# Both halves of each row group back to back; selection, column stage and coefficients behind them; selected taps in the coefficients' bank

## The chip, the core and the metric

The kernel runs on one core of a Trainium2 chip. The metric is the device time of one execution in microseconds. The kernel before took 151.24 us, the median of three runs (150.46 to 151.96).

## What is computed

Two layers in a row on `x` of 8 images, 32 channels, 128 x 128, float32. The first is a dynamic 3 x 3 filter: the mean of each channel gives nine taps for each of 8 groups (a small matrix product, a batch norm, a tanh), and the image is filtered with them. The second takes a Hartley transform, keeps 20 x 20 modes, mixes the channels there, transforms back, and blurs along all four axes, the images' among them.

```python
pooled = x.mean(axis=(2, 3))
lf = jnp.tanh(((pooled @ conv_w.T) - bn_mean) * (bn_gamma / jnp.sqrt(bn_var + BN_EPS)) + bn_beta)
low_part = jnp.sum(xu * lf, axis=3)              # xu: the 9 shifted copies of x, reflected at the border
out_low = (low_part * (inside_all + 1.0) - inside_all * gap) * lamb_l
x = out_low + x * (lamb_h + 1.0)
x_ht = dht_2d(x)                                  # second layer
out_ht = zeros.at[:, :, :M1, :M2].set(compl_mul2d(x_ht[:, :, :M1, :M2], w1))
y = gaussian_smoothing_4d(dht_2d(out_ht) / (H * W))
return y * mask
```

Only 20 x 20 modes of the filtered image are needed, so the kernel never forms it. It transforms each input image, and multiplies the modes by coefficients that follow from the taps; borders are corrected by extra row and column terms.

## The kernel before

Each engine has its own instruction list, written out by hand in program order; semaphores tie them together.

**The image loop** (to about 84 us) runs over n = 0 to 7. `x` comes in through a ring of three images, each in two halves (`hs` 0 and 1), by loads on SP's queue; a load of image n waits until stage 1 of image n - 3 has read that half (`s1_done`).

- PE, `stage1(n, hs, r)` (L370): the row transform; a half is done by r = 0 and r = 1, which accumulate in banks 2 hs and 2 hs + 1. `stage2(n)` (L388): the column transform, 64 matmuls into banks 4 and 5. `logits(n)` (L398): the tap products of image n. `select(n)` (L403): spreads the taps of image n over the partitions, into 32 columns of bank 5. `coefficients(n)` (L414, L418): from those, the mode coefficients into bank 6 and the border coefficients into bank 7.
- DVE, `turn_rows(n, hs)` (L688): moves a half of stage 1 to SBUF, transposed. `turn_columns(n)` (L695): the same for stage 2, into `data`. `products(n)` (L703 to L713): modes times coefficients, columns' borders. `total(n)` (L726): adds the terms of image n into `xht`.
- ACT, `spread_taps(n)` (L582, L585): tanh and scaling of the taps. `keep_kb(n)` (L589): copies the selected taps from PSUM to SBUF (`kb`). `keep_row_coef(n)` (L595): copies the row coefficients for POOL.
- POOL, in this order for each n: `border_rows(n)` (L840 to L853), which waits for the row coefficients; for n = 0 a memset of `rows` (L892); for n < 5 `blur(n)` (L868, L870), the blur over images, which waits for `total(n)`; for n = 5 `planes()` (L878); for n = 5 and 6 `raw_planes(n)` (L884 to L886).

PE's order in the loop is: half 0 r = 0, `select(n-2)`, half 0 r = 1, `coefficients(n-2)`, `stage2(n-1)`, half 1, `logits(n-1)`. DVE's is: `turn_rows(n, 0)`, `products(n-2)`, `turn_columns(n-1)`, `total(n-2)`, `turn_rows(n, 1)`. For n < 2 there is no `select`, no `coefficients`, no `products`. Behind the loop the last images are finished, with dummy matmuls (`keep_busy`, L359) between the steps; in that part `select(7)` waits for tanh, which ACT runs behind its first copy of POOL's planes.

**The mix** (L464) follows from about 84 us: it needs all images, since the blur runs over them. After it the inverse transforms and the stores of the output (16.8 MB) run to the end.

Of the kernel before, what the change touches and what calls it, by code (L numbers as in the profile page):

```python
# [7 lines left out]
N, C, H = 8, 32, 128  # L8
# [37 lines left out]
O_SEL = O_M3 + C  # L46
# [166 lines left out]
def hartley_conv_kernel(nc, x, lt_in, t2_in, coef_in, basis_in, inv_in, tap_in, params, conv_wt, mix_w, out):  # L213
# [4 lines left out]
    HC = C // 2  # L218

    def view(ap, *dims):  # L220
        return bass.AP(tensor=ap.tensor, offset=ap.offset, ap=[ap.ap[0], *[list(d) for d in dims]])

    ctx = ExitStack()
    with ctx:
# [13 lines left out]
        k_tap = sb("k_tap", [NLOG, NTAP])  # L238
# [9 lines left out]
        taps_by_c = sb("taps_by_c", [NLOG, C])  # L248
# [37 lines left out]
        out_done = [sem(f"out_done{i}") for i in range(2)]  # L286

        B_S2, B_COEF = 4, 6
        LOGIT, SELECT, QFN = 16, 16, 256
        B_TURN, B_T, B_F, B_MIX = 1, 3, (5, 6, 7), 4  # L290

        def inv(offset, *dims):
# [61 lines left out]
        def _(pe):  # L354
# [6 lines left out]
            def stage1(n, hs, r):  # L361
                u = n % RING
                if r == 0:
                    pe.wait_ge(x_here[u][hs], 32 * (n // RING) + 32)
                    if n >= 1:
                        pe.wait_ge(y_done, 2 * n - 1 + hs)
                for m in range(2):
                    for g in range(2):
                        k = 8 * m + 4 * hs
                        last = mm(ps[64 * m:64 * m + 64, 2 * hs + g, :], k_lt[64 * g:64 * g + 64, 64 * r:64 * r + 64],  # L370
                                  x_ring[64 * g:64 * g + 64, u, k:k + 4, r, :], start=(r == 0), stop=(r == 1))
                if r == 1:
                    last.then_inc(s1_done, 1)

            def stage2(n):
                u = n % 2
                if n == 0:
                    pe.wait_ge(t2_here, 16)
                pe.wait_ge(y_done, 2 * n + 2)
                if n >= 1:  # L380
                    pe.wait_ge(d_done, n)
                    pe.wait_ge(kb_done, n)
                for s in range(S):
                    for wb in range(4):
                        for ipar in range(2):
                            for m in range(2):
                                at = 16 * ipar + 8 * s
                                last = mm(view(ps[64 * ipar:64 * ipar + 64, B_S2 + m, 8 * s:8 * s + 1], (32, HC), (1, 8)),  # L388
                                          k_t2[64 * m:64 * m + 64, wb, s, :],
                                          y_sb[64 * m:64 * m + 64, u, wb, :, at:at + 8],  # L390
                                          start=(wb == 0), stop=(wb == 3))
                last.then_inc(s2_done, 1)
# [7 lines left out]

            def select(n):
                pe.wait_ge(taps_done, n + 1)
                mm(view(ps[:, B_S2 + 1, SELECT:SELECT + 1], (32, 2), (1, HC)), k_tap[:, O_SEL:], taps_by_c[:, :],  # L403
                   start=True, stop=True).then_inc(sel_done, 1)

            def coefficients(n):
# [17 lines left out]
            pe.wait_ge(lt_here, 16)  # L424
            for n in range(N):
                stage1(n, 0, 0)
                if n >= 2:
                    select(n - 2)
                stage1(n, 0, 1)
                if n >= 2:  # L430
                    coefficients(n - 2)
                if n >= 1:
                    stage2(n - 1)
                stage1(n, 1, 0)
                stage1(n, 1, 1)
                if n >= 1:
                    logits(n - 1)
# [139 lines left out]
        @block.scalar  # L577
        def _(act):
            def spread_taps(n):
                act.wait_ge(logit_done, n + 1)  # L580
                act.wait_ge(tanh_done, n + 1)
                nc.scalar.activation(tanh_sb[0:NTG, :], ps[0:NTG, B_S2, LOGIT:LOGIT + 1], ACT.Tanh,  # L582
                                     bias=bn[0:NTG, 1:2], scale=bn[0:NTG, 0:1]).then_inc(tanh_done, 1)
                act.wait_ge(tanh_done, n + 2)
                nc.scalar.mul(taps_by_c[:, :], spreads[:, :], tanh_sb[:, 0:1]).then_inc(taps_done, 1)  # L585

            def keep_kb(n):
                act.wait_ge(sel_done, n + 1)
                nc.scalar.copy(kb[:, :], view(ps[:, B_S2 + 1, SELECT:SELECT + 1], (32, 2), (1, HC))).then_inc(kb_done, 1)  # L589

            def keep_row_coef(n):
                act.wait_ge(coef_done, n + 1)
                if n >= 1:
                    act.wait_ge(row_step, 3 * n - 2)
                nc.scalar.copy(row_coef[:, :], ps[:, B_COEF + 1, NCOL:NCOL + NROW]).then_inc(row_coef_done, 1)  # L595

            act.wait_ge(setup, 1)
            nc.scalar.activation(bn[:, 3:4], bn[:, 2:3], ACT.Sqrt).then_inc(root_done, 1)
            nc.scalar.activation(bn[:, 7:8], bn[:, 2:3], ACT.Tanh)
            act.wait_ge(taps_here, 48)  # L600
            nc.scalar.copy(tanh_sb[:, :], k_tap[:, O_ONE:O_ONE + 1]).then_inc(tanh_done, 1)
            act.wait_ge(spreads_done, 2)
            for n in range(1, N + 1):
                if n >= 2:
                    keep_kb(n - 2)
                    keep_row_coef(n - 2)
                if n == N:
                    act.wait_ge(eo_done, 3)
                    act.wait_ge(zeroed, 2)
                    place_blurred(nc.scalar.copy, 0)  # L610
                spread_taps(n - 1)
            keep_kb(N - 1)
            place_blurred(nc.scalar.copy, 1)
            keep_row_coef(N - 1)
            place_blurred(nc.scalar.copy, 2).then_inc(placed_act, 1)
            for i, classes in enumerate((range(4), range(2), range(2))):
                act.wait_ge(raw_done, 3 * i + 3)
                for cl in classes:
                    last = place_raw(nc.scalar.copy, i, cl)
                last.then_inc(placed_act, 1)  # L620

            for i in range(2):
                act.wait_ge(mix_done, 2 * i + 1)
                unmix(nc.scalar.copy, i, 0).then_inc(mixed_act, 1)

            def modes_step(n, u):
                act.wait_ge(turned, n + 1)
                if n >= 2:
                    act.wait_ge(t_done, n * 2 - 2)
                place_modes(nc.scalar.copy, 0, n).then_inc(modes_act, 1)  # L630

            def cols_step(n, u):
                act.wait_ge(t_done, n * 2 + 1)
                nc.scalar.copy(cols[:, u, 0:6, :], ps[:, B_T, 0:6 * NW]).then_inc(cols_act, 1)

            def rows_step(n, chunks):
                if n >= 2 and chunks[0] < 3:
                    act.wait_ge(out_done[n % 2], n // 2 * 48)
                for k in chunks:
                    act.wait_ge(f_done, n * 6 + k + 1)  # L640
                    place_rows(nc.scalar.copy, k, n % 2).then_inc(rows_act, 1)

            modes_step(0, 0)
            cols_step(0, 0)
            modes_step(1, 1)
            for n in range(N):
                rows_step(n, (0, 2))
                if n + 1 < N:
                    cols_step(n + 1, (n + 1) % 2)
                if n + 2 < N:  # L650
                    modes_step(n + 2, n % 2)
                rows_step(n, (4,))

        @block.vector
        def _(dve):
# [28 lines left out]
            def turn_rows(n, hs):  # L684
                dve.wait_ge(s1_done, 2 * n + hs + 1)
                if n >= 2:
                    dve.wait_ge(s2_done, n - 1)
                nc.vector.transpose(view(y_sb[:, n % 2, 0, 8 * hs, 0:1], (KINDS, 8), (KINDS * HC, 4), (1, 32)),  # L688
                                    view(ps[:, 2 * hs, 0:1], (1, 1024))).then_inc(y_done, 1)

            def turn_columns(n):
                dve.wait_ge(s2_done, n + 1)
                if n >= 2:
                    dve.wait_ge(row_step, 3 * (n - 2) + 1)
                nc.vector.transpose(data[:, n % 2, :, :].rearrange("p a k -> p (a k)"),  # L695
                                    view(ps[:, B_S2, 0:1], (1, SLOTS), (32, C))).then_inc(d_done, 1)
# [47 lines left out]
            setup_taps()  # L744
            for n in range(1, N):
                turn_rows(n, 0)
                if n >= 2:
                    products(n - 2)
                turn_columns(n - 1)
                if 2 <= n < N - 1:  # L750
                    total(n - 2)
                turn_rows(n, 1)
            total(N - 3)
            turn_columns(N - 1)
            products(N - 2)
# [193 lines left out]
```

## Time and profile before

| | us (share) |
|---|---|
| runs (median, lowest, highest) | 151.24, 150.46, 151.96 |
| the profiled execution's own time | 152.74 |
| its span, first to last instruction | 150.9 |
| PE busy | 125.7 (83%) |
| DVE busy | 79.8 (53%) |
| POOL busy | 55.3 (37%) |
| ACT busy | 40.3 (27%) |
| mean granted TensorE clock | 0.965 |
| chain of waits, share of the span | PE 28%, POOL 27%, DVE 13%, SP's queue 9%, DMA 9%, no wait seen 8%, ACT 1% |

The span is that of one execution; 1.84 us lie around it. A busy share says how much work an engine has, not whether the end waits for it. That is read from the chain of waits, which follows the last instruction back from releaser to releaser. DMA is near full rate to about 60 us (the loads), nearly idle to 94, and busy again to the end (the stores).

### The profile page before, as it was taken

What the parts mean: (1) busy time and instruction counts of PE and PEld (TensorE: products, weight loads), DVE (VectorE), ACT (ScalarE), POOL (GpSimd) and SP (SyncE); (2) the same over time, 40 slices, a digit from 0 to 9 for tenths busy, and PEclk for the clock granted to TensorE, in tenths of its full rate; (3) what the DMA queues carried; (4) which work ended last, traced back from release to release, by engine and by line L of the source; (5) the groups of instructions that cost most, each with busy time, mean ns of one, the idle gap of its engine ahead of it and who ended that gap; (6) DMA issues with size and microseconds to landing.
All of it is one profiled execution on the core that took longest, in us unless ns stands there. A gap on an engine that the chain in (4) does not pass through costs nothing.

```text
span 150.9 us, 5209 instructions
## 1 busy us (share of the span) xinstructions
PE 125.7 (83%) x2308; PEld 71.9 (48%) x2308; DVE 79.8 (53%) x162; ACT 40.3 (27%) x92; POOL 55.3 (37%) x75
## 2 busy tenths in 40 slices
PE   6496558999999999999899797798797987999500
PEld 5132412655463626257567796465463654654200
DVE  0014840856497969595678114664846748444400
ACT  3000410011112020202599311343242423432300
POOL 8980000399876969699974000000000000000000
PEclk9999997589999999999999999999999999999995
DMA  3999999999999998000000000066998989999994
GB/s 99 358 359 321 295 347 362 348 349 372 371 363 380 351 351 273 11 2 4 0 2 0 4 4 4 4 213 242 312 365 300 384 300 329 350 376 380 386 386 158
DMA packets 34839, 37.04 MB, mean 245 GB/s; under 512 B 1162, under 2 KB 34260, under 8 KB 34816
## 3 DMA queue, kind: packets, MB, share of 16 engines
q1 hardware_dynamic: 34816, 36.70, 72.5%
q8 instruction: 18, 0.29, 0.8%
q14 instruction: 5, 0.04, 0.1%
HBM read 19.92 MB, written 16.78 MB: 243 GB/s over the span
## 4 chain that ended last, share of the span: by engine, by line
PE 28%; POOL 27%; DVE 13%; SPq 9%; DMA 9%; issue 8%; ACT 1%; POOLq 0%; DVEq 0%
PE ps L524 11%; POOL acc L870 5%; DMA x_ring<-x 5%; POOL rows L892 5%; SPq L315 5%; PE ps L464 4%; POOL spread L868 4%; PE ps L485 4%; DVE mixed L789 4%; PE ps L505 4%; DMA out<-rows 4%; DVE xht L726 4%; POOL row_prod L840 3%; POOL eo L878 2%; DVE rows L552 2%
## 5 line engine op out<-in xcount | busy, mean ns | idle before, releaser
L370 PE MATMUL ps<-x_ring,k_lt 64*64 64x512 f32 x256 | 34.7, 646 | 6.9 <-DMA x_ring<-x 6.9
L524 PE MATMUL ps<-cols,k_inv 128*64 128x330 f32 (+1 forms) x192 | 31.5, 466 | 4.5 <-DVE rows L552 4.0
L688 DVE STREAM_TRANSPOSE y_sb<-ps 128x1024 f32<-128x1024 f32 x16 | 19.5, 1241 | 18.2 <-PE ps L370 18.2
L524 PEld LDWEIGHTS ps<-cols,k_inv 128*64 128x64 f32 x192 | 13.3, 136 | 18.3 <-issue 11.8
L552 DVE COPY rows<-ps 128x330 f32<-128x330 f32 (+1 forms) x24 | 12.1, 522 | 12.1 <-PE ps L524 10.6
L388 PEld LDWEIGHTS ps<-y_sb,k_t 64*64 64x64 f32 x512 | 15.5, 143 | 5.0 <-DVE y_sb L688 2.7
L388 PE MATMUL ps<-y_sb,k_t 64*64 64x128 f32 x512 | 17.2, 288 | 0.4 <-ACT kb L589 0.4
L552 ACT COPY rows<-ps 128x330 f32<-128x330 f32 (+1 forms) x24 | 11.0, 462 | 23.7 <-PE ps L524 21.9
L370 PEld LDWEIGHTS ps<-x_ring,k_lt 64*64 64x64 f32 x256 | 8.7, 141 | 16.5 <-issue 9.1
L359 PE MATMUL ps<-idle 128*128 128x256 f32 x52 | 14.6, 431 | 1.2 <-DVE idle L657 1.2
L359 PEld LDWEIGHTS ps<-idle 128*128 128x128 f32 x52 | 10.5, 211 | 3.2 <-DVE idle L657 1.2
L726 DVE TENSOR_REDUCE xht<-terms 128x120 f32<-128x720 f32 x8 | 7.2, 898 | 8.8 <-issue 4.8
L840 POOL TENSOR_TENSOR row_prod<-data,row_coef 128x80 f32<-128x80 f32 x16 | 5.3, 353 | 17.7 <-ACT row_coef L595 17.7
L582 ACT ACTIVATE tanh_sb<-ps,bn 72x1 f32<-72x1 f32 x8 | 2.8, 348 | 26.4 <-PE ps L398 26.4
L801 DVE COPY cols<-ps 128x396 f32<-128x396 f32 x8 | 4.6, 571 | 7.4 <-PE ps L505 7.4
L870 POOL TENSOR_TENSOR acc<-acc,spread 128x960 f32<-128x960 f32 (+2 forms) x4 | 8.1, 2037 | 0.3
L485 PE MATMUL ps<-k_inv,mixed 96*32 96x48 f32 (+2 forms) x512 | 6.8, 202 | 1.6 <-issue 1.6
L505 PEld LDWEIGHTS ps<-k_inv,modes 64*64 64x64 f32 x384 | 6.3, 134 | 3.9 <-issue 3.9
L868 POOL TENSOR_TENSOR spread<-xht,k_inv 128x960 f32<-128x960 f32 (+2 forms) x4 | 6.6, 1640 | 4.3 <-DVE xht L726 4.3
L789 DVE SCALAR_TENSOR_TENSOR mixed<-mixed 96x256 f32<-96x256 f32 x18 | 7.6, 421 | 0.7
L464 PE MATMUL ps<-mixin,w_sb 128*32 128x88 f32 x240 | 6.7, 240 | 1.3 <-ACT mixin L574 1.2
L505 PE MATMUL ps<-k_inv,modes 64*64 64x66 f32 x384 | 7.4, 222 | 0.0
(70 smaller groups left out, 133.4 us busy)
## 6 DMA issues: line engine op xcount, KB each, us to landing
x_ring<-x SPq DMA_DIRECT2D x32, 512.0 KB, 8.7
out<-rows SPq DMA_DIRECT2D x16, 640.0 KB, 5.0
out<-rows SPq DMA_DIRECT2D x8, 768.0 KB, 6.2
w_sb<-mix_w SPq DMA_DIRECT2D x2, 960.0 KB, 10.1
k_inv<-inv SPq DMA_DIRECT2D x1, 386.0 KB, 8.6
k_t<-t SPq DMA_DIRECT2D x1, 256.0 KB, 7.2
k_basis<-basis SPq DMA_DIRECT2D x1, 240.0 KB
k_coef<-coef SPq DMA_DIRECT2D x4, 25.4 KB
```

Of the source, the lines that this page charges most:

```text
L359: mm(ps[:, 0, 0:256], idle[:, 0:128], idle[:, :], start=True, stop=True)
L370: last = mm(ps[64 * m:64 * m + 64, 2 * hs + g, :], k_lt[64 * g:64 * g + 64, 64 * r:64 * r + 64], x_ring[64 * g:64 * g + 64, u, k:k + 4, r, ...
L388: last = mm(view(ps[64 * ipar:64 * ipar + 64, B_S2 + m, 8 * s:8 * s + 1], (32, HC), (1, 8)), k_t2[64 * m:64 * m + 64, wb, s, :], y_sb[64 * ...
L464: last = mm(ps[q * C:(q + 1) * C, B_MIX + 2 * hi + bh, at:at + 8 * NCOLS], w_sb[:, s * GRP + grp, :], mixin[:, grp, 1 - s:3 - s, :, :], st ...
L485: last = mm(ps[32 * quad:32 * quad + 32, B_TURN + n % 2, slot * HC:slot * HC + size], mixed[:, j % 2, s, j // 2, n, :], view(k_inv[0:Q * C ...
L505: last = mm(ps[64 * kind:64 * kind + 64, B_T + half, t * NW:(t + 1) * NW], modes[part, u, first:first + 64], k_inv[part, at:at + NW], star ...
L524: last = mm(ps[64 * g:64 * g + 64, B_F[k % 3], 0:nt * NW], inv(O_LH + s * H + r * H // 2, (1, H // 2)), cols[:, u, 6 * g:6 * g + nt, :], s ...
L552: return copy(view(rows[:, u, s, r, 0:1], (3 * 2 * H, nt), (H - HALF, 2), (1, HALF)), view(ps[:, B_F[k % 3], 0:1], (NW, nt), (HALF, 2), (1 ...
L688: nc.vector.transpose(view(y_sb[:, n % 2, 0, 8 * hs, 0:1], (KINDS, 8), (KINDS * HC, 4), (1, 32)), view(ps[:, 2 * hs, 0:1], (1, 1024))).the ...
L726: tr(xht[:, n % 2, :], terms[:, n % 2, :, :], AX.X, ALU.add).then_inc(xht_done, 1)
L789: stt(there, more, float(weight[n, m]), there, op0=ALU.mult, op1=ALU.add).then_inc(shares_done, 1)
L870: tt(acc[:, lo:hi, :], acc[:, lo:hi, :], spread[:, lo:hi, :], ALU.add).then_inc(acc_done, 1)
```

## The change

PE does both parts of half 0 without a break, then `select(n-2)`, `stage2(n-1)` and `coefficients(n-2)` in this order. `select` writes columns 400 to 431 of bank 7 (where the border coefficients take columns 0 to 351) instead of bank 5, so it waits until the coefficients of the image before have been used, and stage 2 no longer waits for `kb_done`. On DVE `turn_columns(n-1)` comes ahead of `products(n-2)`, and `turn_rows(n, 1)` ahead of `total(n-2)`. The part behind the loop keeps its order.

```diff
-        LOGIT, SELECT, QFN = 16, 16, 256
+        LOGIT, SELECT, QFN = 16, 400, 256
...
                 if n >= 1:
                     pe.wait_ge(d_done, n)
-                    pe.wait_ge(kb_done, n)
+                    pe.wait_ge(taps_done, n)
...
             def select(n):
                 pe.wait_ge(taps_done, n + 1)
-                mm(view(ps[:, B_S2 + 1, SELECT:SELECT + 1], (32, 2), (1, HC)), k_tap[:, O_SEL:], taps_by_c[:, :],
+                if n >= 1:
+                    pe.wait_ge(terms_done, n)
+                    pe.wait_ge(row_coef_done, n)
+                mm(ps[:, B_COEF + 1, SELECT:SELECT + C], k_tap[:, O_SEL:], taps_by_c[:, :],
                    start=True, stop=True).then_inc(sel_done, 1)
...
             for n in range(N):
                 stage1(n, 0, 0)
+                stage1(n, 0, 1)
                 if n >= 2:
                     select(n - 2)
-                stage1(n, 0, 1)
+                if n >= 1:
+                    stage2(n - 1)
                 if n >= 2:
                     coefficients(n - 2)
-                if n >= 1:
-                    stage2(n - 1)
                 stage1(n, 1, 0)
                 stage1(n, 1, 1)
...
-                nc.scalar.copy(kb[:, :], view(ps[:, B_S2 + 1, SELECT:SELECT + 1], (32, 2), (1, HC))).then_inc(kb_done, 1)
+                nc.scalar.copy(kb[:, :], ps[:, B_COEF + 1, SELECT:SELECT + C]).then_inc(kb_done, 1)
...
             for n in range(1, N):
                 turn_rows(n, 0)
+                turn_columns(n - 1)
                 if n >= 2:
                     products(n - 2)
-                turn_columns(n - 1)
+                turn_rows(n, 1)
                 if 2 <= n < N - 1:
                     total(n - 2)
-                turn_rows(n, 1)
             total(N - 3)
```

## Rows read from the trace of the kernel before

**Rows 1.** The chain in order of time: start us, us, what.

```profile
28.17 0.30 ACT row_coef L595
...
38.86 0.63 POOL row_prod L840 x2
...
41.23 0.91 DVE xht L726
...
47.77 0.92 DVE xht L726
...
67.28 0.63 POOL row_prod L840 x2
...
83.97 3.50 PE ps L464 x126
```

**Rows 2.** Timeline of POOL, ACT: start, us, instruction xcount [idle before, releaser].

```profile
28.54 0.67 POOL L840 TENSOR_TENSOR row_prod<-data,row_coef 128x80 f32<-128x80 f32 x2 [17.72 <-ACT row_coef L595]
...
36.57 0.29 ACT L595 COPY row_coef<-ps 128x160 f32<-128x160 f32 x1 [1.61 <-PE ps L418]
...
46.88 0.80 POOL L853 TENSOR_TENSOR terms<-k_basis,row_fn 128x120 f32<-128x120 f32 x2
```

**Rows 3.** Timeline of PE, one image (n = 3) at full clock.

```profile
33.31 1.09 PE L370 MATMUL ps<-x_ring,k_lt 64*64 64x512 f32 x8
34.33 0.41 PE L403 MATMUL ps<-taps_by_c,k_tap 74*128 74x32 f32 x2
34.67 1.09 PE L370 MATMUL ps<-x_ring,k_lt 64*64 64x512 f32 x8
35.69 0.41 PE L414 MATMUL ps<-k_coef,kb 11*32 11x240 f32 x4
...
36.44 1.98 PE L388 MATMUL ps<-y_sb,k_t 64*64 64x128 f32 x64
38.23 1.90 PE L370 MATMUL ps<-x_ring,k_lt 64*64 64x512 f32 x16
40.06 0.28 PE L398 MATMUL ps<-data,conv_sb 32*72 32x1 f32 x2
40.28 1.09 PE L370 MATMUL ps<-x_ring,k_lt 64*64 64x512 f32 x8
```

**Rows 4.** Stretches of PE: from:to us, sum, PE busy, granted clock, DMA share, GB/s.

```profile
24.20:24.40 0.20, 0.20 (x5) 0.53 0.95 334
...
31.00:31.20 0.20, 0.20 (x16) 0.91 1.12 353
```

**Rows 5.** Timeline of PE from the start of image 2.

```profile
23.18 1.09 PE L370 MATMUL ps<-x_ring,k_lt 64*64 64x512 f32 x8 [1.92 <-DMA x_ring<-x]
24.20 0.64 PE L403 MATMUL ps<-taps_by_c,k_tap 74*128 74x32 f32 x2
24.76 1.99 PE L370 MATMUL ps<-x_ring,k_lt 64*64 64x512 f32 x8
26.68 0.62 PE L414 MATMUL ps<-k_coef,kb 11*32 11x240 f32 x4
...
28.03 3.42 PE L388 MATMUL ps<-y_sb,k_t 64*64 64x128 f32 x64
31.28 1.89 PE L370 MATMUL ps<-x_ring,k_lt 64*64 64x512 f32 x16
```

**Rows 6.** Timeline of DVE, round n = 3.

```profile
35.83 1.25 DVE L688 STREAM_TRANSPOSE y_sb<-ps 128x1024 f32<-128x1024 f32 x1 [1.33 <-PE ps L370]
37.00 0.56 DVE L703 TENSOR_TENSOR terms<-data,ps 128x240 f32<-128x240 f32 x1
...
38.66 0.69 DVE L695 STREAM_TRANSPOSE data<-ps 128x512 f32<-128x512 f32 x1
```

**Rows 7.** Timeline of PE in the tail.

```profile
75.29 0.41 PE L403 MATMUL ps<-taps_by_c,k_tap 74*128 74x32 f32 x2 [0.48 <-ACT taps_by_c L585]
...
77.32 5.45 PE L359 MATMUL ps<-idle 128*128 128x256 f32 x24
```

## The prediction

> **What bounds the kernel now.** I read the page's chain of waits first, because busy shares mix stages: its shares by engine are PE 28% and POOL 27% (the table above), POOL's almost all in one place. So I read the chain in order of time [rows 1]. From 28.17 to 83.97 us hardly anything but POOL and the DVE reduction `total` (L726) stands in it. That stretch begins with ACT's copy of the first row coefficients. Until then POOL had been idle for 17.72 us; its first `row_prod` starts at 28.54 [rows 2]. Behind it come the memset of `rows` and the first blur, so that the second `row_prod` starts at 38.86, 10.32 us later; four more rounds of `border_rows`, `total` and `blur` take 28.42 us, to 67.28, the first of them from `total` to `total` 47.77 - 41.23 = 6.54 [rows 1]. POOL releases `total` each time: its last step ends at 46.88 + 0.80 = 47.68, and `total` starts at 47.77 [rows 1, 2]. DVE is waiting there.
>
> PE's timeline of one image at full clock has no hole either: half 0 in two pieces of 1.02 (33.31 to 34.33, 34.67 to 35.69), `select` between them 0.34, `coefficients` 0.75, stage 2 1.79, half 1 unbroken 1.83, logits 0.22; 6.97 in all [rows 3]. Four such rounds are 27.88 us against POOL's 28.42. PE is nearly as slow as POOL, but ahead of it: the second copy of row coefficients is done at 36.57 + 0.29 = 36.86, and POOL comes to it at 38.86 [rows 1, 2]. Behind the image loop POOL's planes and its last `border_rows` lead to the mix at 83.97.
>
> The last view is the granted clock at the start of that chain: full until 24.20, 0.50 from there to 31.0, then full again [rows 4]. These are the two levels, 2.4 and 1.2 GHz. Shortly before the fall PE had stood idle for 1.92 us, for x [rows 5].
>
> **The change, part by part.**
>
> *Half 0 unbroken.* A half takes 1.83 us unbroken and 2 x 1.02 = 2.04 split [rows 3]. That saves 0.21 us of PE per image, for 6 images (n = 2 to 7) 1.3 us. I cost it at nothing on the path: PE's round becomes 1.83 + 0.34 + 1.79 + 0.75 + 1.83 + 0.22 = 6.76, while the end waits for POOL. The cover is POOL's backlog of 2.0 us; without it the gain would be these 1.3 us.
>
> *`coefficients` behind stage 2.* At full clock, from the start of half 0 to the start of `coefficients`: before 1.02 + 0.34 + 1.02 = 2.38 us, after 1.83 + 0.34 + 1.79 = 3.96 [rows 3]. So in each round the row coefficients come 1.58 us later. From image 1 on the backlog hides it: the second copy would be done at about 33.0 (start of that image) + 3.96 + 0.88 + 0.29 = 38.1, where 0.88 is 35.69 to 36.57, and POOL comes to it at 38.86 + 1.6 = 40.5. For image 0 nothing hides it: POOL sits idle, and the memset and the whole chain stand behind `border_rows(0)`. The price is 1.58 us, call it 1.6, 1:1 to the mix and, since all of the output part waits for the mix, to the end.
>
> *The same at half clock.* In the profiled execution this very stretch ran at 0.50 [rows 4]. Its rows: second piece of half 0 24.76 to 26.68 (1.92), `select` 0.56, `coefficients` to the copy 26.68 to 28.17 (1.49), stage 2 28.03 to 31.28 (3.25) [rows 1, 5]. If the clock falls at 24.20 and returns at 31.0 again, the new order is: second piece 24.20 + 1.75 (1.92 less what the break cost, an estimate) = 25.95, `select` to 26.5, stage 2 to 29.75, the copy at 29.75 + 1.49 = 31.24: 3.1 us late. If it returned at 27.6, halfway, stage 2 would have done 1.1 of its 3.25, the other 2.15 take 1.1 at double speed, to 28.7, and 0.88 us later, at 29.6, comes the copy: 1.4 us late. If the clock does not fall in either kernel, the price is the 1.6 above. Bounds: 1.4 and 3.1. I take 1.6, for two reasons. In the trace the clock came back when PE had run stage 2 for 3 us [rows 4, 5], and the new order starts stage 2 1.5 us sooner, at 26.5. And the median of the runs, 151.24, lies 1.5 us under the profiled execution's 152.74 (a span of 150.9 and 1.84 around it), about what the slow stretch cost this chain: at full clock the copy would start at 23.18 + 2.38 + 0.88 = 26.44 instead of 28.17, 1.7 us sooner. So most of the runs shown may have been without it.
>
> The Trainium skill ("TensorE: Matmul & The Clock Gate", Part 1) says that the gate's watch on activity runs free of the kernel's start, so that one kernel meets it at another point in each run. One trace can't show that. By it the prices above would belong to different runs of the same kernel, and the sum would lie between 1.4 and 3.1; the spread of the runs shown, 150.46 to 151.96, agrees.
>
> *DVE's order.* The same instructions, none added: `turn_columns` ahead of `products`, `total` behind `turn_rows(n, 1)`. POOL releases `total`, so the question is whether DVE is back at it in time. Between two totals DVE has two `turn_rows` of 1.25, `turn_columns` 0.69 and `products` 1.66 (37.00 to 38.66): 4.9 us [rows 6]. From one total's start to the next POOL takes 6.54 in the shortest round [rows 1]; less 0.9 for `total` itself, the margin is 0.7 us there and more in the others, whose mean is above 7. Cost nothing; beyond the margin each lateness goes 1:1 into the chain. Behind a waiting `total` now stand `turn_rows(n+1, 0)`, `turn_columns`, and for them PE's logits: PE may stand for some tenths there, within its lead on POOL.
>
> *The new waits.* `select` waits for `terms_done` and `row_coef_done` of the image before, whose bank it takes. In the new round `products` ends at about 3.96 + 0.88 + 1.7 = 6.6 us, and the next `select` stands at 6.76 + 1.83 = 8.6: nothing. Stage 2 waits for `taps_done` instead of `kb_done`; `select`, ahead of it on PE, has waited for that already. The copy to `kb` has 1.8 us of stage 2 beside it where it had 1.02 of stage 1: hidden as before. In the tail `select(7)` waits for `products(6)` too, but it already stands behind POOL's planes, ACT's placing and tanh, so nothing.
>
> *SP's queue.* Loads wait for `s1_done`, which comes 0.5 us earlier in a round for half 0 (1.83 for 2.38) and no later for half 1: nothing.
>
> Sum: 0 + 1.6 + 0 + 0 + 0 = +1.6 us on the span; 151.24 + 1.6 = 152.84, say 152.9.
>
> **The rivals.**
>
> 1. *Half clock through the new stage 2.* +3.1 us: 154.3. For it: the fall at 24.20 follows idle time that the change doesn't touch, and the half clock lasted 6.8 us [rows 4, 5]. Against: the median, as above. It decides if the clock is still at half when stage 2 ends, at 29.75.
>
> 2. *Half clock in the tail.* `select(7)` follows POOL's planes and moves by 1.6, the keep-busy block ahead of it by less; PE then stands there for up to 2.1 us where it stood 0.48 [rows 7], as long as the 1.92 ahead of the fall that was seen. Half clock for 6.8 us again would lose up to 3.4 us of PE work; its last keep-busy block ended at 77.32 + 5.45 = 82.77 for a mix at 83.97 [rows 1, 7], which covers 1.2. Up to +2.2 on top of 1.6: 155.0. It decides if the fall comes ahead of that block.
>
> 3. *The gate takes it back: no change.* If the old kernel's runs mostly have the slow stretch and the new one's don't, the copy comes at 23.18 + 3.96 + 0.88 = 28.02 against 28.17: 151.1. It needs a clock that doesn't fall although PE does the same until 24.20.
>
> 4. *Faster: PE is the bound.* If POOL's backlog were large enough to swallow the late coefficients, or its rows mislead, PE's 1.3 us are gained: 149.9. It decides when POOL is not waiting at 28.17, or its rounds are under 6.76; 17.72 us of idle time and a mean round of 28.42 / 4 = 7.1 speak against it [rows 1, 2].
>
> **How the numbers follow.** Forecast 0.58, rival 1 0.19, rival 2 0.09, rival 3 0.10, rival 4 0.04. The forecast's own range is 152.2 to 153.5, by the runs' spread. The range 151.8 to 154.5 leaves out rival 4 (0.04), most of rival 3 (0.08) and the worst of rivals 1 and 2 (0.07): under 2 in 10. About 1% (1.5 us) is what a measurement of this kernel can tell from no change. 152.9 is only just beyond that: of the forecast's 0.58 some 0.33 count as slower and 0.25 as the same. Slower: 0.33 + 0.19 + 0.09 = 0.61. Same: 0.25 + 0.10 = 0.35. Faster: 0.04.
>
> **What would show it.** The first `row_prod` at about 30 us (31.6 in rival 1) instead of 28.54, and every later one and the mix shifted as much. PE's round 6.76 where PE doesn't wait, with small waits at logits. L726 still 0.09 us behind POOL's `terms`; if DVE reaches it later, the margin of 0.7 was wrong. A clock below 1.00 after 68 us would be rival 2. I am wrong if the first `row_prod` is late but the mix is not.

## The result

The kernel after takes 153.63 us, the median of 19 runs (151.88 to 155.91). 19 runs of the kernel before beside them have a median of 151.96 (149.97 to 153.65). The ratio is 1.0128, with a 95% interval of 1.0086 to 1.017; the medians differ by 1.67 us. It is slower by over 1%, inside the range and close to the forecast. The ratio leaves out runs that lie over 1.5% above the fastest of their kernel, the profiled execution of the kernel after among them, so it isn't quite that of the medians.

| | before | after |
|---|---|---|
| the profiled execution's own time | 152.74 | 154.37 |
| its span | 150.9 | 152.5 |
| PE busy | 125.7 | 127.6 |
| DVE, ACT, POOL busy | 79.8, 40.3, 55.3 | 81.3, 40.3, 55.3 |
| start of the first `row_prod` | 28.54 | 29.95 |
| start of the mix | 83.97 | 85.79 |
| from the mix to the end | 66.97 | 66.74 |

In the kernel after the lines stand up to four lower: `stage1` is L370 still, `select` L406, `stage2` L388, `coefficients` L417 and L421, `turn_rows` L691, `total` L729, `row_prod` L843, the mix L467.

The timeline of POOL and ACT of the kernel after answers to [rows 2]. Columns: start us, us, instruction xcount [idle before, releaser].

```profile
29.57 0.29 ACT L598 COPY row_coef<-ps 128x160 f32<-128x160 f32 x1 [2.50 <-PE ps L421]
29.95 0.67 POOL L843 TENSOR_TENSOR row_prod<-data,row_coef 128x80 f32<-128x80 f32 x2 [19.13 <-ACT row_coef L598]
40.23 0.66 POOL L843 TENSOR_TENSOR row_prod<-data,row_coef 128x80 f32<-128x80 f32 x2
...
57.58 1.79 POOL L871 TENSOR_TENSOR spread<-xht,k_inv 128x960 f32<-128x960 f32 x1 [1.52 <-DVE xht L729]
...
61.62 0.67 POOL L843 TENSOR_TENSOR row_prod<-data,row_coef 128x80 f32<-128x80 f32 x2
```

In the same view of the kernel before the second and the fifth `row_prod` are these ([rows 1], another view, has the second at 38.86):

```profile
38.83 0.66 POOL L840 TENSOR_TENSOR row_prod<-data,row_coef 128x80 f32<-128x80 f32 x2
...
59.80 0.66 POOL L840 TENSOR_TENSOR row_prod<-data,row_coef 128x80 f32<-128x80 f32 x2
```

POOL's first idle stretch has grown from 17.72 to 19.13 us. The first `row_prod` comes 1.41 us later, the second 40.23 - 38.83 = 1.40 later. The fifth is 61.62 - 59.80 = 1.82 late, and so is the mix. So most of the loss arises at one point, and 0.4 us between the rows at 40 and 62.

PE from the start of image 2, its next image, and behind the loop `select(7)` and the mix; these answer to [rows 5], [rows 3], [rows 7] and [rows 1].

```profile
22.91 3.51 PE L370 MATMUL ps<-x_ring,k_lt 64*64 64x512 f32 x16 [1.91 <-DMA x_ring<-x]
26.35 0.50 PE L406 MATMUL ps<-taps_by_c,k_tap 74*128 74x32 f32 x2
26.78 1.98 PE L388 MATMUL ps<-y_sb,k_t 64*64 64x128 f32 x64
28.69 0.41 PE L417 MATMUL ps<-k_coef,kb 11*32 11x240 f32 x4
...
31.53 1.95 PE L370 MATMUL ps<-x_ring,k_lt 64*64 64x512 f32 x16
33.41 0.41 PE L406 MATMUL ps<-taps_by_c,k_tap 74*128 74x32 f32 x2
33.75 1.98 PE L388 MATMUL ps<-y_sb,k_t 64*64 64x128 f32 x64
35.65 0.41 PE L417 MATMUL ps<-k_coef,kb 11*32 11x240 f32 x4
...
36.41 1.95 PE L370 MATMUL ps<-x_ring,k_lt 64*64 64x512 f32 x16
38.28 0.28 PE L398 MATMUL ps<-data,conv_sb 32*72 32x1 f32 x2
38.50 1.95 PE L370 MATMUL ps<-x_ring,k_lt 64*64 64x512 f32 x16
...
77.11 0.41 PE L406 MATMUL ps<-taps_by_c,k_tap 74*128 74x32 f32 x2 [1.37 <-ACT taps_by_c L588]
...
85.79 3.35 PE L467 MATMUL ps<-mixin,w_sb 128*32 128x88 f32 x122 [1.19 <-ACT mixin L577]
```

Half 0 of image 2 took 3.51 us, at half clock; stage 2 behind it took 1.98, at full clock. In the next image PE's round is 38.50 - 31.53 = 6.97 us: the same as before, not 6.76.

Stretches of PE show where the clock came back; they answer to [rows 4]. Columns: from:to us, sum, PE busy, granted clock, DMA share, GB/s.

```profile
23.50:24.00 0.50, 0.50 (x8) 0.50 1.03 372
...
26.50:27.00 0.50, 0.50 (x10) 0.93 1.12 356
```

At half level (1.2 GHz) PE ran from 23.16 to 26.57 here, against 24.2 to 31.0 in the kernel before.

The 0.4 us arise in one round, which PE's and DVE's timelines of the kernel after show, with `total(2)` of the round before it.

```profile
49.16 0.90 DVE L729 TENSOR_REDUCE xht<-terms 128x120 f32<-128x720 f32 x1 [0.93 <-POOL terms L856]
...
51.95 1.93 PE L370 MATMUL ps<-x_ring,k_lt 64*64 64x512 f32 x11
54.34 1.08 PE L370 MATMUL ps<-x_ring,k_lt 64*64 64x512 f32 x5 [0.47 <-issue]
...
55.46 1.25 DVE L691 STREAM_TRANSPOSE y_sb<-ps 128x1024 f32<-128x1024 f32 x1 [1.53 <-PE ps L370]
56.64 0.86 DVE L729 TENSOR_REDUCE xht<-terms 128x120 f32<-128x720 f32 x1
```

Within half 1 of image 5 PE stops although nothing it waits for is missing: the half takes 55.35 - 51.95 = 3.40 us where others take 1.87. `turn_rows(5, 1)` therefore starts at 55.46 only, and `total(3)`, now behind it, at 56.64. POOL's terms were done at 56.06. So POOL waits 1.52 us for `total` where 1.07 is usual.

### The profile page after: what moved, and what is told of

It is laid out like the page before. It is cut to its first block, busy times and chain, and to the rows that moved or that the text cites. A ratio compares the mean times of both kernels' runs of the same rounds, so it can differ in the third digit from the quotient of the medians.

```text
span 152.5 us, 5216 instructions
## 1 busy us (share of the span) xinstructions
PE 127.6 (84%) x2308; PEld 71.6 (47%) x2308; DVE 81.3 (53%) x162; ACT 40.3 (26%) x92; POOL 55.3 (36%) x75
## 4 chain that ended last, share of the span: by engine, by line
PE 45%; POOL 14%; DVE 12%; SPq 9%; DMA 9%; issue 5%; ACT 1%; POOLq 0%; DVEq 0%
PE ps L370 12%; PE ps L527 11%; DMA x_ring<-x 5%; PE ps L388 5%; PE ps L488 4%; PE ps L467 4%; SPq L315 4%; DVE mixed L792 4%; PE ps L508 4%; DMA out<-rows 4%; POOL acc L873 3%; DVE xht L729 2%; POOL eo L881 2%; POOL spread L871 2%; DVE rows L555 2%
## 5 line engine op out<-in xcount | busy, mean ns | idle before, releaser
L370 PE MATMUL ps<-x_ring,k_lt 64*64 64x512 f32 x256 | 37.6, 679 | 6.4 <-DMA x_ring<-x 5.4
L691 DVE STREAM_TRANSPOSE y_sb<-ps 128x1024 f32<-128x1024 f32 x16 | 20.0, 1248 | 19.0 <-PE ps L370 18.8
L370 PEld LDWEIGHTS ps<-x_ring,k_lt 64*64 64x64 f32 x256 | 9.7, 145 | 25.8 <-issue 19.3
L388 PE MATMUL ps<-y_sb,k_t 64*64 64x128 f32 x512 | 15.8, 272 | 0.0
L388 PEld LDWEIGHTS ps<-y_sb,k_t 64*64 64x64 f32 x512 | 14.0, 133 | 0.9 <-issue 0.6
L843 POOL TENSOR_TENSOR row_prod<-data,row_coef 128x80 f32<-128x80 f32 x16 | 5.3, 354 | 19.1 <-ACT row_coef L598 19.1
L729 DVE TENSOR_REDUCE xht<-terms 128x120 f32<-128x720 f32 x8 | 7.1, 892 | 8.0 <-POOL terms L856 7.7
L698 DVE STREAM_TRANSPOSE data<-ps 128x512 f32<-128x512 f32 x8 | 5.6, 706 | 4.3 <-PE ps L388 4.2
L467 PE MATMUL ps<-mixin,w_sb 128*32 128x88 f32 x240 | 6.6, 239 | 1.5 <-ACT mixin L577 1.2
```

The costliest lines, as they stand in the source:

```text
L467: last = mm(ps[q * C:(q + 1) * C, B_MIX + 2 * hi + bh, at:at + 8 * NCOLS], w_sb[:, s * GRP + grp, :], mixin[:, grp, 1 - s:3 - s, :, :], st ...
L729: tr(xht[:, n % 2, :], terms[:, n % 2, :, :], AX.X, ALU.add).then_inc(xht_done, 1)
```

## The experiments

Each is timed against the kernel before on the same chip. "Changed kernel" is the kernel after. Line numbers are those of each run's own kernel.

### Only the first coefficients back in their old place

```diff
# changed kernel, the image loop of PE
                 stage1(n, 0, 0)
+                if n == 2:
+                    select(0)
                 stage1(n, 0, 1)
-                if n >= 2:
+                if n == 2:
+                    coefficients(0)
+                if n > 2:
                     select(n - 2)
```

> The changed kernel, with the coefficients of image 0 alone in their old place (ahead of stage 2). If the late first copy of row coefficients is the cost: first row_prod at about 28.4 us instead of 29.95, every later one earlier by about 1.4, ratio to before 0.998 to 1.004. If the cost arises later (PE's two pauses inside stage 1 at 44 and 53 us, or the order on DVE): ratio stays at 1.010 to 1.013.

Measured: 152.59 us, ratio 1.0035 (0.9981 to 1.009). The first row coefficients and `row_prod` of this kernel:

```profile
26.44 0.29 ACT L602 COPY row_coef<-ps 128x160 f32<-128x160 f32 x1 [1.61 <-PE ps L421]
26.81 0.67 POOL L847 TENSOR_TENSOR row_prod<-data,row_coef 128x80 f32<-128x80 f32 x2 [15.99 <-ACT row_coef L602]
```

Moving one image's coefficients back takes back most of the loss, though images 1 to 5 keep the new order and DVE keeps its new order too. The copy comes 26.44 - 23.18 = 3.26 us after the start of image 2, exactly the number of the prediction for the old order at full clock (this trace has no half level there). What is left of the ratio can't be told from 1.

### Only the first coefficients moved, in the kernel before

```diff
# kernel before, the image loop of PE
-                if n >= 2:
+                if n > 2:
                     coefficients(n - 2)
                 if n >= 1:
                     stage2(n - 1)
+                if n == 2:
+                    coefficients(0)
```

> The kernel before, with the coefficients of image 0 alone moved behind stage 2. If the late first copy is the cost: first row_prod at 30.0 to 31.5 us, ratio 1.009 to 1.014. If it arises elsewhere: 0.999 to 1.003.

Measured: 153.64 us, ratio 1.0195 (1.0112 to 1.0279): slower, and by its middle value more than was expected. The first `row_prod` is at 29.99, 1.45 us late, as expected, but the mix is at 86.52, 2.55 us late. DVE and PE show the rest:

```profile
42.70 0.90 DVE L728 TENSOR_REDUCE xht<-terms 128x120 f32<-128x720 f32 x1 [4.38 <-POOL terms L855]
...
44.81 3.64 PE L388 MATMUL ps<-y_sb,k_t 64*64 64x128 f32 x64 [2.38 <-DVE y_sb L690]
```

With DVE's old order the late `total(1)` stands ahead of `turn_rows(3, 1)`. DVE waits 4.38 us there, PE's stage 2 waits 2.38 us for DVE, and behind that wait the clock falls to half level (44.88 to 48.29), so that stage 2 takes 3.64. PE's delay reaches the end at 76.02, where POOL waits 0.54 us for row coefficients. One late chain drags the other engines along if DVE's order ties them together.

### DVE's old order in the changed kernel

```diff
# changed kernel, the image loop of DVE
                 turn_rows(n, 0)
-                turn_columns(n - 1)
                 if n >= 2:
                     products(n - 2)
-                turn_rows(n, 1)
+                turn_columns(n - 1)
                 if 2 <= n < N - 1:
                     total(n - 2)
+                turn_rows(n, 1)
```

> The changed kernel with DVE's order undone (products, turn_columns, total, turn_rows). If the new order on DVE is only what the new place of the coefficients needs: PE's logits wait for products and turn_columns, PE's round becomes about 7.7 us and sets the pace, ratio 1.02 to 1.035. If DVE's order costs something by itself, undoing it helps: 1.005 or less.

Measured: 157.06 us, ratio 1.0284 (1.0235 to 1.0333), as expected. PE waits for DVE once for 2.52 us ahead of a stage 2 (at 45.04), which then runs at half level and takes 3.64 us as in the run above, and at the logits of each of five images:

```profile
51.93 0.28 PE L398 MATMUL ps<-data,conv_sb 32*72 32x1 f32 x2 [0.62 <-DVE data L698]
```

So the new order on DVE is no part of the loss. It is what keeps it at 1.3%.

### The memset of `rows` out of POOL's chain, in both kernels

If POOL's chain is what is late, it must gain when the 6.9 us memset behind the first `border_rows` goes into POOL's idle time ahead of it.

```diff
# both kernels, POOL
             nc.gpsimd.memset(acc[:, REACH + 1:, :], 0.0)
+            nc.gpsimd.memset(rows[:, :, :, :, :], 0.0).then_inc(zeroed, 1)
             for n in range(N):
                 border_rows(n)
-                if n == 0:
-                    nc.gpsimd.memset(rows[:, :, :, :, :], 0.0).then_inc(zeroed, 1)
```

In the kernel before:

> The kernel before, with the memset of rows on POOL ahead of the image loop, in the 17.7 us in which POOL is idle. If the chain from the first copy over the memset sets the end: the second row_prod moves from 38.86 to about 36.9 (then the second copy releases it), ratio 0.987 to 0.993. If PE sets the rounds and POOL only follows: ratio 0.997 to 1.002.

Measured: 151.55 us, ratio 0.9994 (0.9943 to 1.0044): no gain, a miss. In the changed kernel:

> The changed kernel with the same early memset. If the late first copy costs only because the memset stands behind it, the second row_prod comes at about 36.9 in both and the ratio to before is that of the other memset kernel plus what PE's pauses inside stage 1 cost once PE has no lead: 0.988 to 0.999. If the loss of the change lies elsewhere, it stays 1.3% above the other memset kernel: 1.000 to 1.005.

Measured: 151.33 us, ratio 0.9996 (0.9956 to 1.0036): the 1.3% of the change are gone. The kernel before with the early memset, POOL:

```profile
36.83 0.67 POOL L840 TENSOR_TENSOR row_prod<-data,row_coef 128x80 f32<-128x80 f32 x2 [2.71 <-ACT row_coef L595]
...
72.84 0.67 POOL L840 TENSOR_TENSOR row_prod<-data,row_coef 128x80 f32<-128x80 f32 x2 [0.49 <-ACT row_coef L595]
```

The second `row_prod` is 2.0 us earlier (38.83 before), as planned. But POOL now waits for PE's coefficients, 2.71 us here and again at 72.84, and the mix comes at 83.33: of the 2.0 us 0.64 are left. PE is nearly as late as POOL; only some tenths of POOL's backlog can be taken away with profit. Why the change costs nothing beside the early memset isn't shown. The two traces differ in their clock: half level from 24.4 to 31.3 us in the kernel before with the early memset, none there in the changed one. In the changed one PE also waits only 0.9 us ahead of `select(7)`, with no half level behind it. And in the last two runs below, which have the early memset too, the change costs 1.5 to 1.7 us in the loop again. PE of the changed kernel with the early memset waits for x as well:

```profile
52.62 1.95 PE L370 MATMUL ps<-x_ring,k_lt 64*64 64x512 f32 x16 [1.24 <-DMA x_ring<-x]
```

### The mixing weights behind x as well

The next run adds to the early memset that the loads of the mixing weights (two of 960 KB) stand behind all loads of x on SP's queue.

```diff
# changed kernel with the early memset, SP's queue
                     load(n, hs)
-                if n in (4, 5):
-                    cut = slice((n - 4) * part, (n - 3) * part)
-                    sp.dma_start(w_sb[:, cut, :], mix_w[:, cut, :]).then_inc(weights_here[n - 4], 16)
+            for i in range(2):
+                cut = slice(i * part, (i + 1) * part)
+                sp.dma_start(w_sb[:, cut, :], mix_w[:, cut, :]).then_inc(weights_here[i], 16)
```

> The changed kernel with the early memset, and the two loads of the mixing weights behind all loads of x instead of between them. If x was what PE waited for (images 5 and 6) once POOL was no longer late: no such wait, the row coefficients of image 5 at 63 to 64 us instead of 64.6, ratio 0.984 to 0.993. If the loads wait for the ring: as with the early memset alone, 0.996.

Measured: 151.38 us, ratio 1.0021 (0.9978 to 1.0064): a miss. PE's waits for x in the loop are gone; the row coefficients come every 6.97 us (36.68, 43.64, 50.61, 57.58, 64.58). POOL, with rounds of its own of up to 7.5 us, starts them at 37.05 and is the bound again; the mix comes at 82.89. With the change the second coefficients are too late for POOL to begin sooner.

### The clock kept up ahead of image 2, in both kernels

Three dummy matmuls go into each of the two stretches ahead of image 2 in which PE waits.

```diff
# both kernels, the image loop of PE; fill(3): 3 dummy matmuls into bank 6
             for n in range(N):
+                if n == 2:
+                    fill(3)
                 stage1(n, 0, 0)
...
+                if n == 1:
+                    fill(3)
                 stage1(n, 1, 0)
```

In the kernel before:

> The kernel before, with three dummy matmuls (into the still unused bank 6) in each of PE's two idle stretches ahead of image 2, so that the clock does not fall there. If the half clock after 24 us is what splits the runs: full clock from 13 to 80 us, first row_prod at 26.8, ratio 0.988 to 0.994 and a narrower spread. If not: 0.998 to 1.002.

Measured: 150.76 us, ratio 0.9989 (0.9945 to 1.0033). In the profile the clock is full from 12.8 to 142.5 and the mix comes at 82.03; but 4 of the 12 runs lie at 152.36 to 152.69, the others at 150.22 to 150.91. That is the second case of what was expected: the half level ahead of image 2 isn't what splits the runs, as far as one trace can tell. In the changed kernel:

> The changed kernel with the same dummy matmuls. At full clock the coefficients' place alone is left: first row_prod at 28.3 to 28.5, 1.58 us behind the other kernel with dummy matmuls, and the ratio 0.010 above that kernel's, 0.998 to 1.005. If the change costs only through the clock, both kernels with dummy matmuls take the same time. PE's code is 24 instructions longer here: if the two pauses inside stage 1 are waits for code, they move or go; if they come from the work, they stay at image 4 and image 5, half 1.

Measured: 153.89 us, ratio 1.0177 (1.0129 to 1.0224): a miss. These two traces hold the price of the change at full clock. First the kernel before, then the changed one, each from the start of image 2:

```profile
22.92 1.09 PE L374 MATMUL ps<-x_ring,k_lt 64*64 64x512 f32 x8 [0.45 <-DMA x_ring<-x]
26.18 0.29 ACT L603 COPY row_coef<-ps 128x160 f32<-128x160 f32 x1 [1.61 <-PE ps L422]
26.55 0.67 POOL L848 TENSOR_TENSOR row_prod<-data,row_coef 128x80 f32<-128x80 f32 x2 [15.73 <-ACT row_coef L603]
```

```profile
28.07 0.29 ACT L606 COPY row_coef<-ps 128x160 f32<-128x160 f32 x1 [2.50 <-PE ps L425]
28.44 0.67 POOL L851 TENSOR_TENSOR row_prod<-data,row_coef 128x80 f32<-128x80 f32 x2 [17.62 <-ACT row_coef L606]
```

The copy comes 26.18 - 22.92 = 3.26 us after the start of image 2 in the one and 28.07 - 23.06 = 5.01 in the other: 1.75 us. All later `row_prod` up to the last are 1.9 us apart (78.68 and 76.78), where 0.14 is x. The mix however is 85.91 - 82.03 = 3.88 us later: the other 2.0 us are lost in the tail, where the clock of the changed kernel is at half level from 76.20 to 83.03.

### A longer block of dummies in the tail

```diff
# changed kernel with the dummies ahead of image 2, PE behind the loop
             logits(N - 1)
-            keep_busy(4)
+            keep_busy(6)
             select(N - 1)
```

> The changed kernel with dummy matmuls ahead of image 2, as above, and a dummy block ahead of select(7) of 6 instead of 4 matmuls, which fills most of PE's idle 1.9 us there. If that idle time lets the clock fall in the tail and so delays the mix: full clock from 13 to 140 us, the mix at 83.7 to 84.1 instead of 85.9, ratio 1.006 to 1.013. If the mix is late for another reason: ratio 1.015 to 1.02 as without it.

Measured: 152.58 us, ratio 1.0044 (1.0011 to 1.0078), a little less than was expected. That is still slower than the kernel before, and by the two ratios 1.3% less than without the longer block. The clock is full from 12.7 to 145.8, PE waits 0.98 us ahead of `select(7)` where it waited 1.87, and the mix comes 85.35 - 29.91 = 55.44 us behind the first `row_prod`, as in the kernel before (55.43). x landed late in this trace (image 2 starts at 24.52), but its own share is the same: 29.54 - 24.52 = 5.02.

### The changed kernel once more

> The changed kernel once more, for another trace. If the two pauses of PE inside stage 1 (image 4 and image 5, half 1) are waits for the next block of its code, they come at the same instructions again, 1.3 to 1.5 us each, with a packet of the instruction queue ahead of each. If they were an accident of that execution, they don't come back. The first row_prod at 28.3 to 31.6 us, by the clock and by when x lands; the mix 55.8 us behind it, or 2 us later still if the clock falls in the tail.

One run: 154.1 us, beside one of 151.41 of the kernel before. PE and ACT in its trace:

```profile
23.00 1.95 PE L370 MATMUL ps<-x_ring,k_lt 64*64 64x512 f32 x16 [1.80 <-DMA x_ring<-x]
28.02 0.29 ACT L598 COPY row_coef<-ps 128x160 f32<-128x160 f32 x1 [2.50 <-PE ps L421]
...
75.13 0.41 PE L406 MATMUL ps<-taps_by_c,k_tap 74*128 74x32 f32 x2 [1.88 <-ACT taps_by_c L588]
...
85.80 6.32 PE L467 MATMUL ps<-mixin,w_sb 128*32 128x88 f32 x240
```

And its stretches of PE (columns as above):

```profile
26.50:27.00 0.50, 0.50 (x28) 1.00 1.11 350
...
76.50:77.00 0.50, 0.50 (x9) 0.50 0.05 16
78.00:82.80 4.80, 4.80 (x15) 0.50 0.01 3
```

The same kernel, another clock: no half level ahead of the first coefficients, which come at 28.02, but half level from 76.12 to 82.95. The mix starts at 85.80, within 0.01 us of the first trace's 85.79. The two pauses inside stage 1 did not come back; what they were stays open.

### All of it, with and without the change

The last two put early memset, weights behind x and dummies together, and in the tail `coefficients(6)` ahead of the last stage 2, `products(6)` ahead of the last `turn_columns`:

```diff
# PE behind the image loop
             select(N - 2)
-            stage2(N - 1)
             coefficients(N - 2)
+            stage2(N - 1)
# DVE behind the image loop
-            turn_columns(N - 1)
             products(N - 2)
+            turn_columns(N - 1)
```

On top of the changed kernel:

> All of it: the changed kernel with the early memset, the weights' loads last, the dummy matmuls, and behind the loop the coefficients of image 6 ahead of the last stage 2 (on DVE its products ahead of the last turn_columns). If the chain is read rightly, border_rows(5) at about 64, the mix at 80 to 81 and the ratio 0.976 to 0.985. If PE's last stages set the end: mix at 82, ratio 0.988 to 0.993.

Measured: 151.17 us, ratio 0.9992 (0.9951 to 1.0033): a miss. On top of the kernel before:

> The kernel before (coefficients ahead of stage 2), with dummy matmuls ahead of image 2, the early memset, the weights' loads last, and behind the loop the coefficients of image 6 ahead of the last stage 2. Here the row coefficients come 1.6 to 2 us earlier than in the same set of edits on the changed kernel. If the late row coefficients still cost there: row_prod of image 5 at about 62.5 instead of 64.7, mix at 79 to 80, ratio 0.970 to 0.982. If POOL or the loads of x set the pace in both: mix at 81.4 and the ratio as there, 0.995 to 1.000.

Measured: 149.81 us (149.2 to 150.01), ratio 0.9843 (0.9815 to 0.9871). It beats both kernels, though by less than was expected. POOL there:

```profile
34.12 0.67 POOL L848 TENSOR_TENSOR row_prod<-data,row_coef 128x80 f32<-128x80 f32 x2 [2.37 <-ACT row_coef L603]
...
62.96 0.67 POOL L848 TENSOR_TENSOR row_prod<-data,row_coef 128x80 f32<-128x80 f32 x2
...
74.92 0.67 POOL L848 TENSOR_TENSOR row_prod<-data,row_coef 128x80 f32<-128x80 f32 x2 [0.41 <-ACT row_coef L603]
```

With the change these stand at 35.59 and 64.67: the old order is 1.5 to 1.7 us ahead all through the loop. At the mix only 0.4 are left (81.02 against 81.42), because POOL is then so early that its last `row_prod` waits for PE and ACT. The other 1.5 us between the two profiles lie behind the mix, 1.3 of them in pauses of PE that nothing it waits for explains. PE's waits between 80 and 97 us, with the change, then without (columns: what waited, for what: us in total, times, longest):

```profile
PE ps L496 <- issue: 1.6, 2, 0.8
PE ps L475 <- ACT mixin L585: 1.2, 1, 1.2
PE ps L475 <- issue: 1.0, 2, 0.5
```

```profile
PE ps L472 <- ACT mixin L582: 1.2, 1, 1.2
PE ps L493 <- issue: 1.1, 2, 0.8
PE ps L472 <- issue: 0.2, 1, 0.2
```

2.6 us of pauses against 1.3. That the pauses belong to the change, and not to how long the list of instructions has become, wasn't shown.

## Why the prediction was right

**The number: close in part by luck.** The medians differ by 1.67 us where 1.6 was forecast, but neither trace of the changed kernel has the forecast's sum. In both the mix is 1.8 us late. In the first that is 1.41 us at the first `row_prod` and 0.4 at PE's pause. In the second the clock doesn't fall ahead of image 2, so its first `row_prod` is even 0.15 us sooner than in the trace of the kernel before (28.39 against 28.54), and 2.0 us are lost in the tail. How the other runs divide isn't on record.

**`coefficients` behind stage 2: right, and a little small.** The place, the sign and the 1:1 way to the end held: moving image 0's coefficients alone makes the loss or takes it away, and the mix follows the first `row_prod` at 55.43 us before and 55.44 and 55.84 after, where the tail's clock is full. The price at full clock was 1.58 in the prediction and is 1.75. The term that was too small is the time from half 0 to `coefficients`: half 0 unbroken takes 1.88 us, not 1.83, and stage 2 takes 1.90 us up to `coefficients`, not 1.79. Both old values came from rows in which work of the same tile shape stood behind or ahead [rows 3].

**Half 0 unbroken: the saving of 0.21 failed.** PE's round remained 6.97 us. By the rows, what was saved at half 0's break is paid at a new one: before, 2 x 1.02 + 1.79 + 1.83 = 5.66 us for the two halves and stage 2; after, 1.88 + 1.90 + 1.87 = 5.65. In the old order stage 2 and half 1 ran on without a break, since both use 64*64 tiles; now `coefficients` (11*32) stands between them. In either order there are three such runs per image. The step that failed is that I took away one break and didn't count the one that the move makes. The Trainium skill ("TensorEngine Tiling (Array Packing)", Key Properties) says that a change of tiling mode drains the engine, and these rows agree: a neighbour of another shape costs 0.05 us at a half and 0.11 at stage 2. It cost the sum nothing, as the term had been costed at nothing. It also buries rival 4: there was no PE time to gain.

**The same at half clock: the bounds held, each in its place.** The changed kernel's first trace is the case of the early return: 1.41 us, where 1.4 was worked out; but the fall (23.16) and the return (26.57) came 1 us sooner each than in that working. So the first of my two reasons for 1.6 failed: the clock was back before the new stage 2 began (26.78). The second isn't borne out either, since with dummies against the fall the runs of the kernel before still lie in two groups, at a ratio of 0.9989. With half level in both orders the copy comes 28.17 - 23.18 = 4.99 us after the start of image 2 before and 29.57 - 22.91 = 6.66 after, 1.67 apart. Half level through the new stage 2, rival 1, was in no trace. Rival 3's copy at 28.02 was, to the hundredth, in the second trace of the changed kernel; its time of 151.1 wasn't, because of the tail. Of nine profiled executions without dummies ahead of image 2 six show an early fall and three don't; of five with them none does.

The Trainium skill ("TensorE: Matmul & The Clock Gate", Part 1) says that the gate's watch runs free of the kernel's start, so that one kernel meets it at another point in each run. The two traces of the changed kernel agree: PE starts image 2 at 22.91 and 23.00, behind waits of 1.91 and 1.80 us, and the clock falls there in one of them only.

**Half clock in the tail, rival 2: the mechanism was right, its chance too low.** The prediction had PE standing for up to 2.1 us ahead of `select(7)` and a loss of up to 2.2. In the second trace PE stood for 1.88 us, and the mix followed the first `row_prod` at 57.41 instead of 55.4: 2.0 us. With dummies ahead of image 2 the same happened (1.87 us, 57.47). In the first trace the wait was 1.37 and no fall followed, as with the longer block (0.98). So two of these four executions had it; I gave it 0.09. In the first trace PE reached the tail late (its last block ahead of `select(7)` started at 73.75, against 71.26 in the second); that its two pauses thereby spared it the fall is an argument, not shown. None of those with the fall in the tail had the early fall as well.

**DVE's order: right.** `total(2)` waits 0.93 us for POOL's terms in the changed kernel, where 0.7 was the margin. Where POOL has no backlog the order does cost it something: in the changed kernel with the early memset POOL waits 1.29 us for `total` in four rounds, where 1.07 is usual. The one late `total` has its cause in PE's pause. That beside the late coefficients the new order is worth 1.5%, since without it the logits, and once stage 2, wait for DVE, was not in the prediction.

**New waits and SP's queue: nothing on the path, as said.** The wait ahead of `select(7)` is still for ACT's taps. PE waits for x in the loop (0.30 and 1.36 us in the second trace), inside its lead on POOL.

## What to carry to other kernels

Where an engine that sets the pace has been idle and then runs behind with its work, the lateness of the first item counts in full, and that of the later ones only beyond the backlog: here one item in its old place gave back most of the loss, while five later ones may be late for nothing. When a move on TensorE is to save a break between tile shapes, count the runs of one shape in the new order as well; here there were three before and three after. And where TensorE waits longer, half level may follow (behind 1.88 and 1.87 us in the tail here, not behind 1.37 and 0.98), so look at what stands behind every wait that a change lengthens.

## What had not been expected of the hardware

PE paused in the middle of a run of matmuls that waited for nothing: 0.55 us of idle time ahead of 44.99 and 0.47 ahead of 54.34 in the changed kernel's first trace, each in a half that takes some 1.5 us longer than others. The view of the DMA queues shows a packet of an instruction queue about 2 us ahead of each pause; for 42 to 44 us:

```profile
q8 instruction: 1, 0.02, 3.4%
```

The second trace of the same kernel has none of these pauses, though eight such packets stand in it between 20 and 94 us (nine in the first), so a packet alone doesn't make a pause. The run with DVE's old order, whose list for PE is the same, has the second pause again, behind the same 11 matmuls of image 5, half 1, and with a packet between 56 and 57 us:

```profile
57.05 1.93 PE L370 MATMUL ps<-x_ring,k_lt 64*64 64x512 f32 x11
59.43 1.08 PE L370 MATMUL ps<-x_ring,k_lt 64*64 64x512 f32 x5 [0.45 <-issue]
```

That PE was waiting for instructions there is possible, but wasn't shown. Also, a wait of about the same length ahead of image 2 was followed by half level for 6.8 us (1.92 us, kernel before), for 3.4 us (1.91, changed kernel, first trace) and not at all (1.80, second trace).
